# Another order of the calls on four engines in a two-layer graph transformer

### What is the reference?

```python
# layer 0, B=64 graphs, N=128 nodes, F=256 features, H=8 heads
nx = ln(x); q, k, v = nx @ wq + bq, nx @ wk + bk, nx @ wv + bv
attn = softmax(q k^T / sqrt(32) + where(adj > 0, 0.1 * adj * adj, -inf))
x1 = x + (attn @ v) @ wo + bo
x = x1 + gelu(ln(x1) @ w1 + b1) @ w2 + b2
# layer 1
q, k, v = x @ Wq.T + bq, x @ Wk.T + bk, x @ Wv.T + bv
pros = softmax(where(adj == 0, -16384, q k^T))
z = v
for _ in range(4):
    z = 0.9 * pros @ z + 0.1 * v
y = ln(x + z) * gamma + beta
```

### Which lines change?

The lists of calls on GpSimd, TensorE, ScalarE and VectorE are put in another order, over the whole program. No function is changed, no call is added or left out, and every call keeps its waits. The diff is cut to the start, the handover between the layers and the end; between them, many neighbouring calls change places in the same manner.

```diff
@@ gpsimd, start
+            far_edges(0)
             root(0, 0)
+            edge_bias(0)
+            hop_mask(0)
+            far_edges(1)
             root(0, 1)
-            far_edges(0)
-            edge_bias(0)
-            far_edges(1)
             root(0, 2)
...
@@ gpsimd, handover
             normalise_round(5, 0)
             add_b2(3)
             hop_mask(2)
-            hop_mask(3)
-            z_part(0)
-            z_part(1)
-            hop_residual(0)
             normalise_round(5, 1)
             normalise_round(5, 2)
+            z_part(1)
             normalise_round(5, 3)
-            final_root(0, 0)
+            hop_mask(3)
             normalise_round(6, 0)
             normalise_round(6, 1)
+            final_root(0, 0)
...
@@ tensor, start
             keep_busy(6, att_bank)
-            keep_busy(2, up_bank)
+            keep_busy(4, att_bank)
             spread_ln1(0)
             spread_ln1(1)
-            keep_busy(4, att_bank)
             keep_busy(2, att_bank)
+            keep_busy(2, up_bank)
             transpose_input(0)
             spread_final(0)
             spread_final(1)
             spread_rows(2)
+            spread_rows(3)
             feature_major(0, 0)
             feature_major(0, 1)
-            spread_rows(3)
+            transpose_input(1)
             spread_rows(4)
             scores(0, 0)
             scores(0, 1)
             scores(0, 2)
             scores(0, 3)
-            transpose_input(1)
...
@@ tensor, end
             transpose_probs(7, 0)
+            back(2, 0, 0)
+            back(1, 3, 1)
             transpose_probs(7, 1)
-            back(1, 3, 1)
-            back(2, 0, 0)
+            forward(2, 1, 0)
+            forward(2, 0, 1)
             transpose_probs(7, 2)
+            back(2, 1, 0)
+            back(2, 0, 1)
             transpose_probs(7, 3)
-            forward(2, 0, 1)
+            forward(2, 2, 0)
             forward(3, 0, 0)
-            forward(2, 1, 0)
+            forward(2, 1, 1)
             forward(3, 0, 1)
-            back(2, 0, 1)
-            back(2, 1, 0)
             back(3, 0, 0)
+            back(2, 2, 0)
+            back(2, 1, 1)
             back(3, 0, 1)
-            forward(2, 1, 1)
-            forward(2, 2, 0)
             forward(3, 1, 0)
-            back(2, 1, 1)
-            back(2, 2, 0)
-            forward(3, 1, 1)
             forward(2, 3, 0)
             forward(2, 2, 1)
-            back(3, 1, 1)
             back(3, 1, 0)
             back(2, 3, 0)
             back(2, 2, 1)
+            forward(3, 2, 0)
+            forward(3, 1, 1)
+            forward(2, 3, 1)
+            back(3, 2, 0)
+            back(3, 1, 1)
+            back(2, 3, 1)
+            forward(3, 3, 0)
             forward(3, 2, 1)
-            forward(3, 2, 0)
-            forward(2, 3, 1)
             back(3, 2, 1)
-            back(3, 2, 0)
-            back(2, 3, 1)
+            back(3, 3, 0)
             forward(3, 3, 1)
-            forward(3, 3, 0)
             back(3, 3, 1)
-            back(3, 3, 0)
...
@@ vector, start
             norm_stats(0, 0)
             norm_centre(0, 0)
+            square_edges(0)
             norm_apply(0, 0)
             split_low("wq")
+            scale_q_biases()
             input_low(0)
-            scale_q_biases()
+            norm_stats(0, 1)
             split_low("wk")
-            norm_stats(0, 1)
-            square_edges(0)
             norm_centre(0, 1)
             norm_apply(0, 1)
             norm_stats(0, 2)
+            split_low("wv")
+            square_edges(1)
+            input_low(1)
+            mask_round(0, 0)
             norm_centre(0, 2)
-            mask_round(0, 0)
-            input_low(1)
             mask_round(0, 1)
-            split_low("wv")
+            norm_stats(0, 3)
             norm_apply(0, 2)
-            square_edges(1)
-            square_edges(2)
...
@@ vector, handover
             input_low(6)
-            split_hidden(3, 0)
-            invert_sums(5, 0)
             split_hidden(3, 1)
             split_hidden(3, 2)
+            invert_sums(5, 1)
+            take_hop(0, 0, 0)
             split_hidden(3, 3)
+            invert_sums(5, 2)
+            add_down(3)
+            invert_sums(5, 3)
             keep_round(6, 0)
+            keep_round(6, 1)
             mask_round(6, 0)
-            invert_sums(5, 1)
-            invert_sums(5, 2)
-            invert_sums(5, 3)
-            keep_round(6, 1)
             keep_round(6, 2)
-            add_down(3)
-            take_hop(0, 0, 0)
...
@@ vector, end
             final_stats(2, 0)
-            take_hop(3, 2, 1)
             take_hop(3, 2, 0)
+            take_hop(3, 1, 1)
             take_hop(2, 3, 1)
             final_norm(2, 0)
             final_stats(2, 1)
-            take_hop(3, 3, 1)
+            take_hop(3, 2, 1)
             take_hop(3, 3, 0)
             final_norm(2, 1)
             final_stats(3, 0)
+            take_hop(3, 3, 1)
             final_stats(3, 1)
             final_norm(3, 0)
             final_norm(3, 1)
```

More of the change, by code:

```diff
@@ L395, in _ @@
             normalise_round(3, 2)
+            hop_split_low("hwv")
             normalise_round(3, 3)
+            add_b2(1)
+            residual(3)
+            z_part(0)
             normalise_round(4, 0)
-            add_b2(2)
+            hop_residual(0)
+            root(1, 3)
             normalise_round(4, 1)
-            residual(3)
-            root(1, 3)
             normalise_round(4, 2)
             normalise_round(4, 3)
+            add_b2(2)
             normalise_round(5, 0)
@@ L763, in _ @@
             down(0, 1)
+            down(0, 2)
+            mlp_transpose(1)
+            down(0, 3)
             weigh(2, 0)
@@ L801, in _ @@
             weigh(3, 3)
+            feature_major(5, 0)
+            output(3)
+            up(2, 1)
+            feature_major(5, 1)
+            up(2, 2)
             scores(5, 0)
@@ L812, in _ @@
             mlp_transpose(3)
+            transpose_probs(4, 0)
+            transpose_probs(4, 1)
             down(2, 2)
+            up(3, 0)
+            transpose_probs(4, 2)
+            forward(0, 0, 0)
             down(2, 3)
-            up(3, 0)
-            transpose_probs(4, 0)
+            up(3, 1)
+            transpose_probs(4, 3)
+            back(0, 0, 0)
             transpose_input(6)
[L818 to L821, removed]
+            down(3, 0)
+            up(3, 2)
             feature_major(6, 0)
-            up(3, 2)
-            forward(0, 0, 0)
+            up(3, 3)
+            down(3, 1)
+            down(3, 2)
             feature_major(6, 1)
-            up(3, 3)
-            down(3, 0)
-            down(3, 1)
+            down(3, 3)
             scores(6, 0)
@@ L832, in _ @@
             scores(6, 3)
-            down(3, 2)
-            down(3, 3)
-            back(0, 0, 0)
+            forward(0, 1, 0)
+            forward(0, 0, 1)
             values(6)
-            forward(0, 0, 1)
-            forward(0, 1, 0)
-            transpose_probs(5, 0)
             back(0, 0, 1)
             back(0, 1, 0)
-            transpose_input(7)
+            transpose_probs(5, 0)
             forward(0, 1, 1)
             forward(0, 2, 0)
-            transpose_probs(5, 1)
+            transpose_input(7)
             back(0, 1, 1)
             back(0, 2, 0)
-            feature_major(7, 0)
+            transpose_probs(5, 1)
             forward(0, 2, 1)
             forward(0, 3, 0)
+            feature_major(7, 0)
+            back(0, 2, 1)
+            back(0, 3, 0)
             transpose_probs(5, 2)
             transpose_probs(5, 3)
-            back(0, 3, 0)
             feature_major(7, 1)
+            forward(0, 3, 1)
             forward(1, 0, 0)
-            back(0, 2, 1)
             scores(7, 0)
+            back(0, 3, 1)
+            back(1, 0, 0)
             scores(7, 1)
@@ L1019, in _ @@
             split_high("wk")
-            copy_rows(2)
             copy_rows(0)
             copy_rows(1)
+            split_high("wv")
+            copy_rows(2)
+            copy_rows(3)
+            split_high("wo")
             copy_qk(0, 0)
-            split_high("wv")
             copy_qk(0, 1)
-            copy_rows(3)
+            input_high(1)
             copy_rows(4)
-            split_high("wo")
-            input_high(1)
+            mlp_part_high(0)
             exponentials(0, 0)
-            mlp_part_high(0)
-            exponentials(0, 1)
             copy_qk(1, 0)
             copy_qk(1, 1)
+            exponentials(0, 1)
+            input_high(2)
             exponentials(0, 2)
-            input_high(2)
-            mlp_part_high(1)
             exponentials(0, 3)
@@ L1050, in _ @@
             exponentials(2, 0)
+            mlp_part_high(1)
+            exponentials(2, 1)
             copy_qk(3, 0)
+            mlp_part_high(2)
             copy_probs(1, 0)
             copy_probs(1, 1)
-            exponentials(2, 1)
             copy_probs(1, 2)
```

(138 more changed lines are left out.)

170 lines of the change are left out of this document (70 added, 100 removed).

### Where does the old version spend its time?

One profiled execution on the slowest core, in us unless ns is written; L12 is line 12 of the kernel. 1 busy time (PEld: TensorE's weight loads), 2 busy tenths in 40 slices (PEclk: granted clock), 3 DMA queues, 4 the chain that ended last, 5 costly groups with the idle time before them and its releaser, 6 DMA issues.

```text
span 170.9 us, 5204 instructions; the slowest of 8 cores (170.5 to 170.9 us)
## 1 busy us (share of the span) xinstructions
PE 158.2 (93%) x1924; PEld 145.3 (85%) x1924; DVE 140.2 (82%) x545; ACT 132.2 (77%) x435; POOL 85.0 (50%) x93
## 2 busy tenths in 40 slices
PE   7998798999999999999999999999989998999930
PEld 7997787798899998999998999999978875898720
DVE  2689999999999993999944999763998579797993
ACT  3188999999999998649995379669758899994410
POOL 1129489386491159432750024099470196788132
PEclk9999999999999999999999999999999999999995
DMA  4999720000000000000000000000000000001211
GB/s 147 222 321 323 217 71 4 0 4 2 4 0 0 6 2 0 0 4 2 0 4 0 4 2 0 4 0 0 4 2 4 0 4 2 4 2 35 96 61 61
DMA packets 5689, 6.90 MB, mean 40 GB/s; under 512 B 544, under 2 KB 4896, under 8 KB 5664
## 3 DMA queue, kind: packets, MB, share of 16 engines
q1 hardware_dynamic: 5248, 6.29, 12.1%
q10 hardware_dynamic: 416, 0.28, 0.5%
HBM read 5.52 MB, written 1.05 MB: 38 GB/s over the span
## 4 chain that ended last, share of the span: by engine, by line
PE 57%; DVE 20%; ACT 11%; issue 6%; POOL 4%; POOLq 0%; DVEq 0%; ACTq 0%
PE bank L486 9%; PE bank L628 9%; PE bank L648 7%; ACT probs L979 6%; PE bank L569 6%; PE bank L676 6%; DVE probs L1324 5%; PE bank L444 3%; PE bank L512 3%; PE bank L685 3%; PE bank L505 3%; PE bank L550 3%; POOL probs L320 2%; PE bank L461 2%; PE bank L598 2%
## 5 line engine op out<-in xcount | busy, mean ns | idle before, releaser
L979 ACT ACTIVATE probs<-probs,least 128x128 f32<-128x128 f32 x128 | 49.8, 402 | 1.7 <-DVE least L1324 1.7
L320 POOL TENSOR_TENSOR probs<-probs,shares 128x512 f32<-128x512 f32 x32 | 32.8, 1042 | 33.3 <-DVE shares L1333 33.2
L979 ACT ACTIVATION_READ_ACCUMULATOR probs<-probs,least 128x1 f32 x128 | 25.6, 200 | 0.0
L266 POOL TENSOR_TENSOR rstd<-var_eps,neg_half 128x2 f32<-128x2 f32 x8 | 6.5, 809 | 28.1 <-DVE var_eps L1227 27.9
L1008 ACT ACTIVATE hid<-bank,cols 128x256 f32<-128x256 f32 x32 | 13.5, 475 | 9.0 <-PE bank L628 8.8
L648 PE MATMUL bank<-w_hi,hid_hi 128*128 128x256 f32 x64 | 18.2, 285 | 0.1
L648 PE MATMUL bank<-w_lo,hid_hi 128*128 128x256 f32 x64 | 17.8, 279 | 0.0
L648 PE MATMUL bank<-w_hi,hid_lo 128*128 128x256 f32 x64 | 17.8, 278 | 0.0
L569 PE MATMUL bank<-ident,probs 128*128 128x128 f32 x128 | 17.1, 276 | 0.8 <-POOL probs L320 0.5
L992 ACT ACTIVATE probsT<-bank 128x512 f32<-128x512 f32 x32 | 17.4, 607 | 0.3 <-PE bank L569 0.3
L1014 ACT ACTIVATE raw_mlp<-bank 128x256 f32<-128x256 f32 x32 | 12.0, 389 | 6.5 <-PE bank L676 5.9
(11 more groups left out here) (138 smaller groups left out, 483.6 us busy)
## 6 DMA issues: line engine op xcount, KB each, us to landing
raw_mlp<-w SPq DMA_DIRECT2D x2, 1024.0 KB, 12.2
acts<-x_in SPq DMA_DIRECT2D x4, 256.0 KB, 7.1
out<-acts SPq DMA_DIRECT2D x8, 128.0 KB, 2.0
adj_sb<-adj_in SPq DMA_DIRECT2D x4, 128.0 KB, 7.3
wq_raw<-wq ACTq DMA_DIRECT2D x1, 256.0 KB, 4.5
wk_raw<-wk SPq DMA_DIRECT2D x1, 256.0 KB, 6.8
wv_raw<-wv SPq DMA_DIRECT2D x1, 256.0 KB, 7.2
wo_raw<-wo SPq DMA_DIRECT2D x1, 256.0 KB, 7.8
```

Source lines behind the costliest of these rows:

```text
L320: nc.gpsimd.tensor_tensor(part, part, shares[n % 2][:, r, :, :].unsqueeze(3) .broadcast_to([128, PAIR, KH, N]), ALU.mult).then_inc(normali ...
L979: last = nc.scalar.activation(probs[n % 2][:, j, h, :], probs[n % 2][:, j, h, :], ACT.Exp, scale=-1.0, bias=least[n % 2][:, j, h:h + 1], a ...
```

### What were the times without the change?

| what | us |
|---|---|
| median of 3 runs (172.54 to 172.62) | 172.6 |
| span of the profiled execution, slowest core | 170.9 |
| spans of the eight cores | 170.5 to 170.9 |
| TensorE matmul busy (PE) | 158.2 (93%) |
| TensorE weight load busy (PEld) | 145.3 (85%) |
| VectorE busy (DVE) | 140.2 (82%) |
| ScalarE busy (ACT) | 132.2 (77%) |
| GpSimd busy (POOL) | 85.0 (50%) |
| chain that ended last, by engine | PE 57%, DVE 20%, ACT 11%, issue 6%, POOL 4% |

### What did the forecast say?

TensorE was taken to bound the middle, other engines the start, 20 to 40 us, the handover and the end. Terms of +0.5, -1.0 and -0.8 us summed to -1.3 us, giving 171.3 us, range 169.0 to 173.3 us.

### Did it help?

Slower: a run takes 0.93% more time than it did.

| kernel | median us | lowest to highest | ratio to the kernel before, 95% interval |
|---|---|---|---|
| before | 172.6 | 172.33 to 172.62 | |
| changed | 174.18 | 173.58 to 174.54 | 1.0093 (1.0069 to 1.0116) |

The changed kernel is slower by 0.9%, 1.6 us. The profiled execution is the fastest one (173.58 us, slowest core 171.8 us).

A forecast was written before the change was run, and what follows sets the result against it.

The forecast's parts named there:

- start: First microseconds: two more keep_busy calls run before the spreading of the LN1 rows, counted as +0.5 us.
- handover near 120 us: Second layer's hops: one z_part fewer ahead of three GpSimd normalise rounds, VectorE inverts sums earlier; counted as -1.0 us.
- end: Last stages hold three, two, one hop chains; last hop about 0.3 us later, one final_stats left behind it; -0.8 us.
- The strongest way to the other side: 20 to 40 us: no VectorE/ScalarE slack, later start carried through, TensorE starved, no gain at 120 us; 173.6 us; slower 0.22.

### Why was the prediction wrong?

The prediction was 171.3 us, faster; measured were 174.18 us, 1.6 us slower than before. Its three terms (start, handover near 120 us, end) describe real shifts; the step that failed is "Nothing is added or removed; each term is a shift", the assumption that each instruction keeps the duration that the trace of the kernel before shows. Apart from the start it had no term for the time before 47 us, and TensorE lost 2.3 us between 32 and 43 us.

- **The main cause.** In the new order three normalise rounds of GpSimd run beside norm_centre(0, 3), norm_apply(0, 3) and mlp_part_low(2) of VectorE, and these take 1.64, 1.79 and 1.26 us in place of 0.87, 0.88 and 0.42: 2.5 us more on an engine that is busy for 19.7 of the 20 us from 20 to 40 us. With these three rounds cut to 4 of 128 columns the changed kernel took 172.15 us, 2.03 us less; in a pair of runs on the same chip, both with five more warm-up matmul calls, the cut took 174.02 to 171.86 us. The same cut in the kernel before, where none of the three rounds meets such an instruction, moved TensorE's progress from 36 us of its work on by no more than 0.05 us; its only usable time, 174.39 us, was set by one core and does not help. On one core the kernel with cut rounds was ahead by 0.23 us from the start, by 0.79 us more behind norm_centre and by 0.78 us more behind norm_apply, and these 1.80 us were then carried unchanged by VectorE, GpSimd and TensorE alike up to 42 us.
- **Not the shorter GpSimd work, for the first two rounds.** With and without the cut, behind these two rounds GpSimd sits idle for 1.42 us until VectorE has squared the edges of the third pair, so it was VectorE that set when GpSimd went on. A smaller part is GpSimd's own order: behind that wait, residual(1) and far_edges(3), 2.4 us together, now stand ahead of the last two rounds of sweep 1. The transposes that wait for these rounds begin at 39.05 us before, at 41.30 in the changed kernel and at 39.91 with the cut, so 1.39 us of their delay go with the cut and 0.86 stay, which the kernel with cut rounds makes up later.
- **Which instructions.** The stretched ones read both inputs from SBUF (x and the LN rows; raw and high weights). The masks, whose scores lie in PSUM, took the same 0.28 us each in both kernels, beside normalise rounds or not. The Trainium skill, page "SBUF — State Buffer", section "Who interferes with whom", says that a VectorE instruction with two SBUF inputs contends with a GpSimd instruction that reads SBUF; its section "SBUF: two separate sides" says that the one that starts first holds the ports for its whole length while the other is blocked. For the rounds the traces agree: the cut round of 16 columns took 1.10 us beside a 1.20 us weight split that began 0.16 us before it. For every GpSimd instruction they do not: in the kernel before, far_edges(3), which reads the int32 edges from SBUF and runs from 29.74 us for 1.07 us, was under way when norm_centre(0, 3) began at 30.11 us, and this one took its 0.87 us all the same. Here the measurement decides. Nor are the calls with two SBUF inputs the only ones: in the kernel before, VectorE's copy of the gelu result, which has one, took 1.01 us in place of 0.42 at 111 us, with GpSimd at work beside it.
- **Start, counted as +0.5 us.** The two warm-up calls did move the spreading of the LN1 rows by 0.86 us, but the first transposed probabilities begin at 29.77 against 29.72 us: the delay was absorbed, while weight and edge work (the low part of wo, square_edges(2)) now stands behind it in VectorE's list. That this made the room was not tried by itself.
- **Handover near 120 us, counted as -1.0 us.** The gain came: TensorE is 2.30 us late before it and 0.61 us behind it, 1.7 us, of which 0.7 us are given back by 149 us; on the slowest core TensorE waits 1.2 us for hops from 137 to 152 us, against 0.2 us before. That 1.0 us is left is in part luck. The forecast spoke of work moved out of the way of three normalise rounds; the same move also freed VectorE's split_hidden(3, 1) to (3, 3), which take 3.5 us in sum in place of 6.8. Which of the two makes the gain was not tried.
- **End, counted as -0.8 us.** The mechanism was right, one final_stats left behind the last hop, but the size was off. The last take_hop begins 2.45 us later than before (median of the cores 166.76 against 164.31 us), not 0.3 us: 1.3 us of it is the lateness of TensorE, and 1.15 us fall to the last stages, of which the very last now runs one hop chain alone. The last instruction of VectorE is 1.05 us late, so against TensorE's 1.3 us the end gave 0.25 us in place of 0.8.
- **The strongest way to the other side** in the prediction (173.6 us) said that VectorE and ScalarE have no slack from 20 to 40 us, so that TensorE starves again. The place was right, and that VectorE has no slack there; the source of the loss was not: it spoke of a later start and of a mask or copy behind other work. Putting three such placements back gained nothing (174.31 us); TensorE then waited 1.97 us at once in place of three shorter waits.
- **The clock is a side effect.** TensorE waits 1.2 us for masks near 22 to 24 us, and on some cores its granted clock then falls to 1.2 GHz at 24 to 28 us (three of eight cores in the run with only the first 30 us of the new order, none in the trace of the changed kernel). Filling the wait with warm-up matmuls took the fall away on all cores and brought 0.16 us, within the spread.

What stays open: the third stretch and the work on GpSimd behind it act together, and the runs do not split them. The run with only the first 30 us of the new order was late by 2.0 us with 1.4 us of stretching, so the order costs something besides. A version that took the instructions apart by order alone kept all the work and came to 173.94 us, 0.24 us less; it removed only 0.8 us of the stretching, as other pairs met, and made GpSimd the last to arrive. So it is shown that the loss goes when these three meetings go, and how the first two are passed on; that taking them apart by order alone, with all the work kept, wins the loss back is not shown.

### What carries over to other kernels?

Where VectorE and GpSimd both run close to full, a term of a reordering is not only who waits for whom, but also which instructions run at the same moment: list those of VectorE with two SBUF inputs, and the copies, and give each the chance to be doubled if a GpSimd instruction like the normalise round lands beside it. A duration that grows between two traces of the same instruction can be a wait that no wait view shows; compare durations call by call before looking at waits. Look at where they grow: here it mattered from 26 to 47 us, where VectorE has no slack, while near 72, 97 and 107 us TensorE stayed full beside stretched VectorE calls (10.00 of every 10 us). And a wait that is put back is no gain when the engine that it waited for is itself late.

### What did the runs show of the hardware?

VectorE's norm_apply took 0.88 us alone and 1.79 us beside a normalise round, and the round itself 1.04 and 1.93 us: both directions pay in turn. A GpSimd tensor_scalar of 1.07 us over 128x256 int32 did not stretch the norm_centre that began 0.37 us after it (0.87 us). TensorE's granted clock fell to 1.2 GHz on some cores behind waits of only 0.46 and 1.19 us that lay close together, in an otherwise busy stretch, while on other cores of the same run, with the same waits, it did not.
